# Positions on partitions four apart, border copies of two channel chunks each, and x units in pairs at both ends of a band

**Trace summary.** One profiled execution on the slowest core, in us unless ns is written; L12 is line 12 of the kernel. 1 busy time (PEld: TensorE's weight loads), 2 busy tenths in 40 slices (PEclk: granted clock), 3 DMA queues, 4 the chain that ended last, 5 costly groups with the idle time before them and its releaser, 6 DMA issues. The chain is left out here.

```text
span 932.2 us, 34606 instructions; the slowest of 8 cores (924.4 to 932.2 us)
## 1 busy us (share of the span) xinstructions
PE 786.1 (84%) x13931; PEld 612.9 (66%) x13931; DVE 669.4 (72%) x2420; ACT 610.6 (66%) x1265; POOL 568.3 (61%) x506
## 2 busy tenths in 40 slices
PE   6778898999877978999977978999977787899984
PEld 4556766777656856677755856677755675577762
DVE  4571567999971557999992366999988163578886
ACT  3563177999774068899865057899868106689874
POOL 3230147898882046899884035898987003589997
PEclk9868989999988989999998989999999998889996
DMA  6784411122214421122213521122222530001111
GB/s 166 218 264 93 97 54 53 53 62 70 62 43 99 85 78 52 54 70 62 70 53 73 110 79 53 45 62 70 62 78 69 117 67 27 20 28 53 53 53 51
DMA packets 42847, 70.57 MB, mean 76 GB/s; under 512 B 7360, under 2 KB 38472, under 8 KB 42688
## 3 DMA queue, kind: packets, MB, share of 16 engines
q1 hardware_dynamic: 40449, 61.26, 23.2%
q10 hardware_dynamic: 2240, 7.11, 3.6%
HBM read 41.55 MB, written 12.58 MB: 58 GB/s over the span
## 5 line engine op out<-in xcount | busy, mean ns | idle before, releaser
L713 ACT ACTIVATE kept<-ps 64x256 f32<-64x256 f32 (+3 forms) x384 | 188.2, 490 | 170.8 <-PE ps L668 122.3
L713 ACT ACTIVATE area<-ps 128x384 f32<-128x384 f32 (+4 forms) x450 | 221.6, 552 | 101.3 <-PE ps L703 41.9
L1073 POOL TENSOR_TENSOR small<-small,power 128x4 f32<-128x4 f32 (+4 forms) x98 | 135.4, 1382 | 80.7 <-DVE small L883 78.5
L1105 POOL TENSOR_TENSOR area<-area 128x768 f32<-128x768 f32 x64 | 94.1, 1470 | 85.8 <-DVE area L1010 85.5
L1058 DVE TENSOR_SCALAR area<-area,cols 128x512 f16<-128x512 f16 x192 | 129.0, 722 | 2.8 <-ACT area L713 2.4
L1003 DVE TENSOR_TENSOR area<-ps,table 128x384 f32<-128x384 f32 x144 | 66.4, 507 | 62.7 <-PE ps L532 59.4
L447 PE MATMUL ps<-wv_s,win 97*64 97x96 f32 x1428 | 89.4, 277 | 22.6 <-ACT win L713 19.9
L1130 POOL CAST area<-area 128x1536 fp8e5<-128x1536 f16 x64 | 96.7, 1510 | 18.9 <-DVE area L1058 18.9
L970 DVE COPY v_own<-ps 128x408 f32<-128x408 f32 (+1 forms) x64 | 38.2, 608 | 89.5 <-PE ps L568 88.9
L447 PEld LDWEIGHTS ps<-wv_s,win 97*64 97x64 f32 x1428 | 74.5, 156 | 38.9 <-issue 28.0
L624 PEld LDWEIGHTS ps<-kept,area 128*64 128x64 f32 x1536 | 69.5, 145 | 43.2 <-issue 39.4
(11 more groups left out here) (84 smaller groups left out, 1589.5 us busy)
## 6 DMA issues: line engine op xcount, KB each, us to landing
kept<-in_xr SPq DMA_DIRECT2D x93, 192.0 KB, 2.5
area<-in_xw SPq DMA_DIRECT2D x64, 192.0 KB, 2.5
out<-area SPq DMA_DIRECT2D x64, 192.0 KB, 1.9
conv_own<-in_own SPq DMA_DIRECT2D x16, 384.0 KB, 6.7
area<-v_own ACTq DMA_DIRECT2D x40, 102.0 KB
area<-v_own SPq DMA_DIRECT2D x40, 102.0 KB
conv_halo<-in_halo SPq DMA_DIRECT2D x16, 192.0 KB, 7.0
area<-v_own ACTq DMA_DIRECT2D x60, 25.5 KB
```

The source lines that it names most:

```text
L713: return nc.scalar.activation(o, i, ACT.Copy, scale=scale)
L1073: gp.tensor_tensor(small[:, k, 2, lo:hi], small[:, k, 1, lo:hi], power[:, lo:hi], ALU.pow).then_inc(s_rl, 1)
L1105: gp.tensor_tensor(pp, pp, rowmax.unsqueeze(2).broadcast_to([128, 12, 64]), ALU.subtract).then_inc(s_sub, 1)
```

**Starting point.**

| what | value |
|---|---|
| time, median of 3 | 937.43 us (936.42 to 937.81) |
| profiled execution's own time | 934.03 us |
| its span, slowest core (core 3) | 932.2 us |
| spans of the cores | 924.4 to 932.2 us |
| mean granted clock, die 0 and die 1 | 0.932, 0.943 |
| busy: PE, DVE, ACT, POOL | 84%, 72%, 66%, 61% |

**Task.**

```python
x = x + conv_attention(_ln_c(x))            # x: (4, 96, 256, 256), layer norm over channels
t = _to_tokens(x); t = t + ffn(_ln_t(t))    # 96 -> 384 -> 96, float8e5 operands, float16 results
x = _from_tokens(t, x)

# conv_attention: 3 heads of 32, windows of 8 x 8 shifted by 4
V, QK = _conv1x1(x, Wv, bv), _conv1x1(x, Wqk, bqk)
out  = softmax(q * SCALE @ k.T + bias + MASK) @ v          # in each window, rolled back
conv = depthwise 5 x 5 of V with reflected borders + bdw
return _conv1x1(conv + out, Wp, bp)
# ffn: quantised linear, relu, quantised linear
```

**Patch.**

1. Positions are placed on partitions four apart: position p of a half goes to partition 4 * (p % 16) + p // 16. Runs of positions that cross a multiple of 16 become two copies, so a half has 9 border copies in place of 7 (13 in place of 10 for the wrapped band); each copy now carries two chunks (two parts of a row), so there are two sets of copies a band in place of four, 18 issues a queue in place of 28 in a plain band. Host-side tables, the bias table and the wrap copies follow the placement.
2. x units run in pairs in the steps 0 to 3 and 13 to 15; step 5 has none ahead of a plain band. Ahead of the wrapped band step 5 has one, and the steps 16 and 17 have pairs. The loop ends at step 21 for both kinds. The values of one unit come a step later.
3. The first set of copies is issued in step 18 (20 ahead of the wrapped band), and the `from_own` products of the groups 0 to 3 of the next band run at the end of the steps 18 and 19 (20 and 21). The banks of the convolution are reordered: the bank that waits for the last FFN result is now that of group 4, not of group 3.

```diff
+UNIT_STEPS = (0, 0, 1, 1, 2, 2, 3, 3, 4, 6, 7, 8, 9, 10, 11, 12, 13, 13, 14, 14, 15, 15)
+UNIT_STEPS_WRAP = UNIT_STEPS[:9] + (5,) + UNIT_STEPS[9:] + (16, 16, 17, 17)
+LATE_VALUES = 17
+PLAIN_ROW0 = 4
+OWN_EARLY = {False: {18: (0, 1), 19: (2, 3)}, True: {20: (0, 1), 21: (2, 3)}}
+V_STORED = {False: 18, True: 20}
+def place(p):
+    return 4 * (p % 16) + p // 16
...
-            return STEPS if nxt is None else max(STEPS, step_of(units_of(nxt) - 1)[0] + 4)
-        def step_of(u):
-            return (u, 0) if u < UN else (UN + (u - UN) // 2, (u - UN) % 2)
+            return STEPS
...
-            return u >= UN and whole(u, wrap)
+            return len(units_at(step_and_place(u, wrap)[0], wrap)) == 2 and whole(u, wrap)
...
-        CONV_BANKS = 4, 5, 6, 7, 0, 1, 3
+        CONV_BANKS = 4, 5, 6, 3, 7, 0, 1
...
-            yield own, own + LAST_ROWS, 16, -1, 0
-            yield own + 16, own + FIRST_ROWS, 16, 1, 0
-            yield own + 32, other + OUTER, 16, 0, side
...
+            to = 0
+            for half, of, n, down, side in runs:
+                while n:
+                    parts = min(n, 16 - of % 16)
+                    yield own + place(to), half + place(of), parts, down, side
+                    to, of, n = to + parts, of + parts, n - parts
...
-            for stored in ((), (9, 10), (11, 12, 13, 14), (15,))[chunk]:
+            for stored in ((9, 10), (11, 12, 13, 14, 15))[pair]:
                 eng.wait_ge(s_st[stored % STORES], 16 * UN // STORES)
...
-                    eng.dma_start(view(area, REGION * chunk + PART * row, parts, (1, n), at=to),
-                                  view(v_own, v_at(chunk, source) + side, parts, (1, n), at=of)
-                                  ).then_inc(s_halo[chunk], 16)
+                    eng.dma_start(view(area, REGION * 2 * pair + PART * row, parts, (REGION, 2), (1, n), at=to, every=4),
+                                  view(v_own, v_at(2 * pair, source) + side, parts, (PLANE, 2), (1, n), at=of, every=4)
+                                  ).then_inc(s_halo[pair], 16)
...
                 for g in range(GROUPS + OPEN):
-                    if g < GROUPS:
-                        from_own(g)
+                    if g < GROUPS and not (band and g < 4):
+                        if g == 4:
+                            pe.wait_ge(s_o16, UN)
...
+                        from_own(g, wrap)
                     if g >= OPEN:
-                        from_halo(g - OPEN)
+                        from_halo(g - OPEN, wrap)
...
+                    for g in OWN_EARLY[nxt].get(n, ()) if nxt is not None else ():
+                        if g == 0:
+                            pe.wait_ge(s_ve, units_of(nxt))
+                        free(CONV_BANKS[g])
+                        from_own(g, nxt)
```

More of the change, by code:

```diff
@@ L51, with main_unit @@
 STEPS = UN + LAG + 4
-VH = HD + 1
+UNIT_STEPS = (0, 0, 1, 1, 2, 2, 3, 3, 4, 6, 7, 8, 9, 10, 11, 12, 13, 13, 14, 14, 15, 15)
[4 more added lines that the diff above has]
+V_STORED = {False: 18, True: 20}
+VH = HD + 1
+def place(p):
+    return 4 * (p % 16) + p // 16
+def main_unit(k, wrap):
+    early = PLAIN_ROW0 if wrap else MAIN_WRAP
+    return k if k < early else MAIN_WRAP - 1 if k == early else k - 1
 def build(nc, xr, xw, wqk, wv, wva, wp, bdw, w1, b1, w2, b2, ident, own, halo, pick, rel, wm1, wm2, bm2, ones, masks,
@@ L87, in build, with view @@
         power, eps = sb("power", [128, 12]), sb("eps", [128, 12])
-        def view(t, offset, parts, *dims, at=0):
+        def view(t, offset, parts, *dims, at=0, every=1):
             whole = t[:]
             step = whole.ap[0][0]
-            return bass.AP(whole.tensor, whole.offset + at * step + offset, [[step, parts]] + [list(d) for d in dims])
+            return bass.AP(whole.tensor, whole.offset + at * step + offset, [[every * step, parts]] + [list(d) for d in dims])
         def cutter(t, size):
@@ L169, in build @@
         masks_s = early(192).rearrange("p (k m) -> p k m", k=3)
+        runs_s = early(HEADS * 64).rearrange("p (h m) -> p h m", h=HEADS)
         b2_f = early(C)
@@ L191, in build @@
         s_v, s_ve = sem("s_v"), sem("s_v_stored")
-        s_halo = [sem(f"s_halo{k}") for k in range(C // CHUNK)]
+        s_halo = [sem(f"s_halo{k}") for k in range(2)]
         s_qk0, s_qk0_e = sem("s_first_qk"), sem("s_first_qk_stored")
@@ L240, in unit_of, with step_and_place @@
                 return True, UNIT * u, min(UNIT, NB - UNIT * u)
-            m = u - EDGE_UNITS
+            m = main_unit(u - EDGE_UNITS, wrap)
             return False, UNIT * m, min(UNIT, NB * rows_of(wrap) - UNIT * m)
+        def step_and_place(u, wrap):
+            steps = UNIT_STEPS_WRAP if wrap else UNIT_STEPS
+            return steps[u], u > 0 and steps[u - 1] == steps[u]
         def mixed(u, t, first, end):
@@ L264, in last_step, with values_step, values_at, values_banks @@
         def last_step(nxt):
-            return STEPS if nxt is None else max(STEPS, step_of(units_of(nxt) - 1)[0] + 4)
-        def step_of(u):
-            return (u, 0) if u < UN else (UN + (u - UN) // 2, (u - UN) % 2)
+            return STEPS
         def units_at(n, nxt):
-            return [] if nxt is None else [u for u in range(units_of(nxt)) if step_of(u)[0] == n]
-        def columns(u):
-            n, second = step_of(u)
+            return [] if nxt is None else [u for u in range(units_of(nxt)) if step_and_place(u, nxt)[0] == n]
+        def values_step(u, wrap):
+            late = u == LATE_VALUES + wrap
+            return step_and_place(u, wrap)[0] + (3 if late else 2)
+        def values_at(n, nxt):
+            return [] if nxt is None else [u for u in range(units_of(nxt)) if values_step(u, nxt) == n]
+        def values_banks(n):
+            return (5, 7) if n < UN // 2 else (5, 4, 0)
+        def columns(u, wrap):
+            n, second = step_and_place(u, wrap)
             return n % 3, 8 if second else 4
@@ L299, in qk_bank @@
         def qk_bank(n):
-            return 3 if n else 2
+            return 3 if n else 1
         def va_bank(n):
@@ L320, in halo_copies, with copy_borders @@
             own, other, side = 64 * w, 64 * (1 - w), 1 if w else -1
-            yield own, own + LAST_ROWS, 16, -1, 0
-            yield own + 16, own + FIRST_ROWS, 16, 1, 0
-            yield own + 32, other + OUTER, 16, 0, side
[L324 to L327, removed]
+            runs = ((own, LAST_ROWS, 16, -1, 0), (own, FIRST_ROWS, 16, 1, 0), (other, OUTER, 16, 0, side),
+                    (other, LAST_ROWS, 4, -1, side), (other, OUTER, 4, 1, side),
+                    (other, LAST_ROWS + 12, 4, -1, 0), (other, FIRST_ROWS + 8, 4, 1, 0))
+            to = 0
[4 more added lines that the diff above has]
+                    to, of, n = to + parts, of + parts, n - parts
         def border_copies(wrap):
-            return 20 if wrap else 14
-        def copy_borders(eng, w, chunk, wrap):
-            if chunk == 0:
+            copies = [down for w in range(2) for _, _, _, down, _ in halo_copies(w)]
+            return len(copies) + (copies.count(1) if wrap else 0)
+        def copy_borders(eng, w, pair, wrap):
+            if pair == 0:
                 eng.wait_ge(s_ve, units_of(wrap))
-            for stored in ((), (9, 10), (11, 12, 13, 14), (15,))[chunk]:
+            for stored in ((9, 10), (11, 12, 13, 14, 15))[pair]:
                 eng.wait_ge(s_st[stored % STORES], 16 * UN // STORES)
@@ L396, in body @@
             def body(band, wrap, nxt):
-                for chunk in range(1, C // CHUNK):
-                    copy_borders(sp, 0, chunk, wrap)
+                copy_borders(sp, 0, 1, wrap)
                 sp.wait_ge(s_arrived, 4)
@@ L417, in body @@
                         loaded = XIN_RING
-                    while nxt is not None and loaded < units_of(nxt) and step_of(loaded - XIN_RING)[0] + 1 <= n:
+                    while nxt is not None and loaded < units_of(nxt) and step_and_place(loaded - XIN_RING, nxt)[0] + 1 <= n:
                         if shared_until(loaded - XIN_RING, nxt):
@@ L422, in body @@
                         loaded += 1
-                    if nxt is not None and n == last_step(nxt) - 1:
+                    if nxt is not None and n == V_STORED[nxt]:
                         copy_borders(sp, 0, 0, nxt)
@@ L534, in scores, with out_of, from_own @@
                 return last
+            def out_of(g, k, w, wrap):
+                nb = NB * rows_of(wrap)
+                return ps[64 * w:64 * w + 64, CONV_BANKS[g % 7], nb * k:nb * k + nb].rearrange(
+                    "p (r b) -> p r b", b=NB)
+            def from_own(g, wrap):
+                chunk, first = divmod(GROUP * g, CHUNK)
+                for k in range(GROUP):
+                    for w in range(2):
+                        mm(out_of(g, k, w, wrap), conv_own[:, GROUP * g + k, 64 * w:64 * w + 64],
+                           view(v_own, v_at(chunk, 1, first + k), 128, (PART, rows_of(wrap)), (1, NB)),
```

(72 more changed lines are left out.)

**Predicted.** A serial path between the bands, the drain then TensorE's convolution (72.6 us), was taken as the bound. Saving 41 us there and giving back 32 left 9 us gained: 928 us, range 916 to 941.

**Outcome.** The edit cost 4.8% of the run time.

The changed kernel takes 980.88 us (978.21 to 982.85, 4 runs) against 936.92 us before: a ratio of 1.0476, 95% interval 1.0436 to 1.0516. It is 44 us slower. The profiled execution took 982.85 us, its slowest core 981.1 us. In some executions one die of the chip runs at a lower granted clock and takes some per cent longer; these are left out of the times and ratios.

What follows compares the result with a forecast made beforehand.

Steps and rivals of the forecast that it cites:

- the saving between the bands: Three boundaries: 12 us less at each of two plain ones and 17 ahead of the wrapped band, in all 41 us.
- Price of the pairs: Attention steps: a second unit costs near 1.6 us through DVE's and ScalarE's work, 10 us a band, 30 us in three.
- The drain: Plain boundary: about 25 us of drain after the change, judged from the last band without x units; 43.8 us before.
- ScalarE's issuing: Plain boundary: some 7 us for the copies, which still stall ScalarE, now in step 18.
- The early products: Convolution at a plain boundary: 28 group products left at 0.86 us (24 us), with 3 us at their ends.
- The first band: Start of the first band: first set of copies twice as big and landing later, at a price of 2 us.
- The boundary ahead of the wrapped band: Last boundary: three drain steps go as well, an estimated 17 us less there.
- The placement: Layout of positions on partitions: costs no engine anything.
- a way to the slower side: Copies: double issue time, ScalarE stalling the drain 13 us, second set late, pairs over 2 us; about 944 us; slower 0.19.

**Why the prediction was wrong.**

The prediction was 928 us, 9 us faster; the kernel took 980.9, 44 us slower. The main cause of the outcome is that the saving between the bands did not exist, while the price of the pairs was paid in full and the two-part copies added theirs. By the medians of the cores the steps with pairs cost 29 us, the first band 7 us, and the three boundaries, where 41 us were to be saved, cost 10 us. Two runs that split the change show it: the new schedule alone made the kernel before 28 us slower (ratio 1.0305), and the placement with the two-part copies, on the old schedule, made it 19 us slower (1.0201). The saving failed on two things in the drain. The units of its last full steps are still worked on there: without them a plain boundary was 10 us shorter. And TensorE waits for ScalarE while that issues copies: with SyncE issuing them the whole kernel was 20 us faster than the changed one.

1. Price of the pairs: the prediction moved six units a band to steps with another unit, at 1.6 us each, 10 us a band. This size held. The steps of the three bands took 10.7, 10.6 and 7.8 us more, in the full change and nearly the same with the schedule alone. The reason given, the load of VectorE and ScalarE, was only in part right, so some of this was luck. In the steps compared, GpSimd's serial chain waited 0.92 us longer for VectorE's statistics, and spent 0.63 us more on the power over 12 columns instead of 8, which the prediction did not have.

2. The drain: this is the step that failed. The prediction took the drain of the last band, about 25 us of which lie before its last FFN result, as that of a plain boundary after the change, because no unit starts behind step 15. Yet a unit's work goes on for two to three steps. With pairs in 14 and 15 it sat in steps 16 and 17, which took 14.8 and 8.6 us where the last band's take 7.2 and 4.5: 11.7 us too little in the forecast. Without those four units (their work left out) the boundary was 10 us shorter. Over its six steps the drain took 38.3 us before and 27.4 us in the last band, so the prediction saw 11 us to save. The schedule alone brought it to 34.6, a saving of 4 us, and the full change took it to 50.0.

3. ScalarE's issuing: the prediction gave it 7 us on the path, in step 18. The issuing took 7.7 us, but it cost TensorE more. Before, ScalarE's 6.65 us stood at the end of the loop, where TensorE had three groups of products to do meanwhile and waited only 3.63 us. In step 18 TensorE had nothing left in its order that did not wait for ScalarE and idled 10.36 us. With these copies issued by SyncE the plain boundaries fell by 10 to 12 us and the kernel took 960.7 us.

4. The early products: the forecast took four of 32 group products off the path. At a plain boundary they were added to it instead. They stand in TensorE's order ahead of the FFN product that the drain waits for, and took 2.99 and 2.80 us for two groups each, at the lower clock; with the copies issued by SyncE two groups took 1.64 us. The convolution became 3.4 us shorter for it. Moving them back left the time where it was within its uncertainty and shortened a plain boundary by 1 to 2 us.

5. The first band: forecast 2 us for the doubled first set of copies, measured 7 us (first scores at 115.9 us, before at 108.5). In a run with the same copies and the old schedule TensorE waited 7.9 us for the first set, in place of 3.2 us in the kernel before, and the granted clock fell during that wait: 1.63 us a group instead of 0.93 for the next ones. The Trainium skill, page "TensorE: Matmul & The Clock Gate", section "Part 1: The HAM clock gate (the "warmup" mystery)", says that the lower clock is the state without activity; the rows agree, with a granted clock of 0.50 over the last part of the wait and the first group behind it.

6. The boundary ahead of the wrapped band: forecast 17 us less, measured 2.0 us more (96.0 to 98.0). The 5 us allowed for its three dropped steps were not the error: before, the stretch from the last scores to the next band's first product was 6.3 us longer there than at a plain boundary (52.1 against 45.8 us). What failed is ScalarE's issuing again, and more than at a plain boundary. Its 13 copies took 12.38 us in step 20, and TensorE idled 14.12 us for an FFN product behind them. That took back what the early products and the end of the waits for copies (6.6 us before) gave. With all 26 copies issued by SyncE TensorE waited 12.55 us for their landing instead, and the boundary was only 1.3 us shorter. The schedule alone gave nothing here either (97.9 us).

7. The placement: said to cost no engine anything. No cost was seen, but that it gains was missed. With two-part copies and the old schedule the contiguous kernel took 971.5 us and the one four apart 955.6. The Trainium skill, page "SBUF — State Buffer", section "Door 1: The DMA port swizzle", says that four neighbouring partitions share one DMA port, so that 16 neighbours reach few ports; the runs agree in direction (11.27 us against 8.23 us to issue the same bytes), but ports themselves are in no trace here.

The prediction also named a way to the slower side, at 944 us: copies twice as long to issue, ScalarE stalled for 13 us instead of 7, a late second set, and pairs over 2 us. At a plain boundary none of this happened: ScalarE was held 7.7 us, no product waited long for the second set (at most 1.0 us on one core, nothing on most), and pairs cost 1.6 us. Ahead of the wrapped band the stall of that size did come, 12.4 us. On contiguous partitions a two-part set did take ScalarE twice as long in the first band, 11.27 us against 5.32 us for seven one-part copies.

Still open: the sum of the two halves (5.06%) and the whole (4.76%) agree within their intervals, so whether the early issue and the early products, which neither half has, gained anything on balance isn't settled. If the halves simply add up, the medians of the boundaries put it at 4 and 3 us lost at the two plain ones and 4 us gained ahead of the wrapped band (an estimate). How much of the longer boundaries is the lower clock (0.70 over the drain against 0.87) rather than the waits themselves was not run separately. GpSimd's part in the price of a pair is read from the trace and was not run by itself, and the new order of banks was never run apart from the two-part copies.

**What to carry to other kernels.**

Before a drain is priced from a run without some work, follow one item of that work through all its stages: work that starts in the last full step still runs steps later. DMA issues on a compute engine belong where the others have something to do that doesn't wait for that engine; moved "earlier" into a drain they can cost more than at its end (10.36 and 14.12 us of idle TensorE here, against 3.63 us before). A product moved into a pipeline's tail is only free if it stands behind a wait in its engine's order, not ahead of what the next stage waits for.

**What the hardware showed beyond expectation.**

- The issue time of a copy between partitions depends on how its partitions lie: at the same bytes, 7 contiguous copies of two parts held ScalarE 11.27 us, and 9 copies four apart 8.23 us. The longest single issue of the whole execution was 5.0 us contiguous and 1.7 us four apart.
- GpSimd's power of small operands grows with their columns: 1.01 us for 4 columns, 1.64 us for 8, 2.27 us for 12 on 128 partitions, as means of the changed kernel.
